# Where the radial network's matmuls stand in a two-tile software pipeline (graph attention, Trainium2)

## What was changed

It moves the three layers of the radial network within a pair of steps, and reorders DVE and ACT around them. No instruction of the steady steps is added or removed but waits.

PE: `z1` of pair k+2 is split. Its first half stands after the transposes of the even step, its second after those of the odd step, each before `aggregate`. `z2(k+1)` stands in the even step after the values. `radial(k+1)` stands in the odd step between `a_ps` and `v_ps`. The wait for `rads` moves from before the transposes to before the aggregate; waits for `h1` and `h2` are new.

DVE: in even steps `mark` comes before `accumulate`. In odd steps `scale_rad` comes before `sil`, and the softmax piece after it. Two softmax pieces move a step later: the backward scan from step 3 to 4, the rest of that from 4 to 5.

ACT: `second` and the second part of `prepare_hotT` go to the odd step before silu, `first` to the odd step after silu; the first part (now `measure`) stays in the even step.

```diff
 # DVE, softmax pieces
-                    elif j == 3:
+                    elif j == 4:
                         dve.tensor_tensor_scan(bwd[:, :][:, ::-1], pen[:, 1:TE + 1][:, ::-1], shifted[:, :][:, ::-1], -BIG, ALU.add, ALU.max).then_inc(s_soft, 1)
...
-                    elif j == 4:
+                    elif j == 5:
                         dve.wait_ge(s_soft, k + 4)
...
 # DVE, step
                         dve.wait_ge(s_xT, t + 1)
+                        if j % 2 == 0:
+                            dve.wait_ge(s_rads, t // 2 + 1)
                         dve.tensor_tensor(msgT[:, j % 2], xT_ps[:, :], rads[:, j % 4], ALU.mult).then_inc(s_msg, 1)
                     if group(g - 1) and j == 14:
                         soft(g - 1, j)
-                    if there(t - LAG):
-                        accumulate(*later(g, j, -LAG))
                     if j % 2 == 0:
                         if there(t + 2 - LAG):
                             mark(*later(g, j, 2 - LAG))
-                    elif there(t + 1 - LAG):
-                        weigh(*later(g, j, 1 - LAG))
-                    if group(g - 1) and j != 14:
-                        soft(g - 1, j)
+                        if there(t - LAG):
+                            accumulate(*later(g, j, -LAG))
+                        if group(g - 1) and j != 14:
+                            soft(g - 1, j)
+                    else:
+                        if there(t - LAG):
+                            accumulate(*later(g, j, -LAG))
+                        if there(t + 1 - LAG):
+                            weigh(*later(g, j, 1 - LAG))
+                        if there(t + 1):
+                            scale_rad(*later(g, j, 1))
                     if there(t):
                         dve.wait_ge(s_sil, t + 1)
                         dve.scalar_tensor_tensor(sil[:, j % 8], a_ps[:, :], 0.25, sil[:, j % 8], ALU.mult, ALU.add).then_inc(s_al, 1)
-                        if j % 2 and there(t + 1):
-                            scale_rad(*later(g, j, 1))
+                    if j % 2 and group(g - 1):
+                        soft(g - 1, j)
...
 # ACT, step
-                    if there(t) and j % 2 == 0:
-                        k = t // 2
-                        if k + 1 < NPAIR:
-                            second(k + 1)
-                        if k + 2 < NPAIR:
-                            first(k + 2)
+                    if j % 2 and there(t + 1):
+                        second((t + 1) // 2)
+                        prepare_hotT(*later(g, j, 1))
...
                         act.activation(sil[:, j % 8], a_ps[:, :], ACT.Silu, bias=ba[:, :]).then_inc(s_sil, 1)
+                    if j % 2 and there(t + 3):
+                        first((t + 3) // 2)
...
-                    if there(t) and j % 2 == 0 and there(t + 2):
-                        prepare_hotT(*later(g, j, 2))
+                    if j % 2 == 0 and there(t + 2):
+                        measure(*later(g, j, 2))
...
 # PE
-                def z1(k):
+                def z1(k, r):
                     u = k % (UA // 2)
-                    pe.wait_ge(s_attr[u], 64 * (k // (UA // 2)) + 64)
-                    for r in range(2):
-                        last = pe.matmul(z_ps[:, 0, CE * r:CE * (r + 1)], lhsT=w1[:, r], rhs=attr[:, 2 * u:2 * u + 2].rearrange("p i e -> p (i e)"),
-                                         start=True, stop=True)
-                    last.then_inc(s_z1, 1)
+                    if r == 0:
+                        pe.wait_ge(s_attr[u], 64 * (k // (UA // 2)) + 64)
+                        need(pe, s_h1, k)
+                    product = pe.matmul(z_ps[:, 0, CE * r:CE * (r + 1)], lhsT=w1[:, r], rhs=attr[:, 2 * u:2 * u + 2].rearrange("p i e -> p (i e)"),
+                                        start=True, stop=True)
+                    if r:
+                        product.then_inc(s_z1, 1)
...
                 def radial(k):
+                    pe.wait_ge(s_h2, k + 1)
...
                     if there(t):
-                        if j % 2 == 0:
-                            pe.wait_ge(s_rads, t // 2 + 1)
                         pe.wait_ge(s_gath[j % U], 64 * (4 * g + j // U) + 64)
...
                         last.then_inc(s_xT, 1)
+                        if there(t // 2 * 2 + 4):
+                            z1(t // 2 + 2, q)
+                        if q == 0:
+                            pe.wait_ge(s_rads, t // 2 + 1)
...
                         pe.matmul(a_ps[:, :], lhsT=wa[:, :], rhs=msgT[:, q], start=True, stop=True).then_inc(s_a, 1)
+                        if q and there(t + 1):
+                            need(pe, s_run, 2 * (t - LAG) + 2)
+                            radial((t + 1) // 2)
                         need(pe, s_vout, t)
...
                         last.then_inc(s_v, 1)
-                        if q:
-                            k = t // 2
-                            need(pe, s_run, 2 * (t - LAG) + 2)
-                            if k + 1 < NPAIR:
-                                radial(k + 1)
-                            if k + 2 < NPAIR:
-                                z2(k + 2)
-                            if k + 3 < NPAIR:
-                                z1(k + 3)
+                        if q == 0 and there(t + 2):
+                            z2(t // 2 + 1)
```

More of the change, by code:

```diff
@@ L1209, in second, with measure, prepare_hotT @@
                     act.activation(h2[:, :], z_ps[:, 1, :], ACT.Silu, bias=b2[:, :]).then_inc(s_h2, 1)
-                def prepare_hotT(g, j):
-                    t = G * g + j
-                    k = t // 2
+                def measure(g, j):
+                    k = (G * g + j) // 2
                     act.wait_ge(s_rows[k % 2], 80 * (k // 2) + 80)
                     act.activation(apart[:, :, :], rows_bc[:, k % 2, :, 0:REL_W].bitcast(bf16), ACT.Square, bias=row_below[:, :]).then_inc(s_apart, 1)
-                    act.wait_ge(s_apart, k + 2)
-                    need(act, s_D, t - 2)
+                def prepare_hotT(g, j):
+                    act.wait_ge(s_apart, (G * g + j) // 2 + 2)
                     act.activation(hotT[:, j % 4:j % 4 + 2].rearrange("p n (i e) -> p (n i) e", i=2), apart[:, :, :], ACT.Relu, bias=1.0, scale=-1.0).then_inc(s_hotT, 1)
@@ L1246, in step @@
                         act.activation(drop[:, :], drop[:, :], ACT.Exp).then_inc(s_exp, 1)
-                    if there(t) and j % 2 == 0 and there(t + 2):
-                        prepare_hotT(*later(g, j, 2))
+                    if j % 2 == 0 and there(t + 2):
+                        measure(*later(g, j, 2))
                 act.activation(row_below[:, :], row_number[:, :], ACT.Copy, scale=-1.0).then_inc(s_apart, 1)
                 act.wait_ge(s_apart, 1)
+                measure(0, 0)
+                prepare_hotT(0, 0)
                 first(0)
@@ L1253, in _ @@
                 first(1)
-                prepare_hotT(0, 0)
                 stream(act, step)
@@ L1361, in step @@
                         last.then_inc(s_v, 1)
-                        if q:
-                            k = t // 2
-                            need(pe, s_run, 2 * (t - LAG) + 2)
-                            if k + 1 < NPAIR:
-                                radial(k + 1)
-                            if k + 2 < NPAIR:
-                                z2(k + 2)
-                            if k + 3 < NPAIR:
-                                z1(k + 3)
+                        if q == 0 and there(t + 2):
+                            z2(t // 2 + 1)
                         if there(t + 1):
                             dst_part(*later(g, j, 1))
-                z1(0)
-                pe.wait_ge(s_h1, 1)
+                for r in range(2):
+                    z1(0, r)
+                z1(1, 0)
                 z2(0)
-                z1(1)
-                pe.wait_ge(s_h2, 1)
+                z1(1, 1)
                 radial(0)
-                pe.wait_ge(s_h1, 2)
-                z2(1)
-                z1(2)
                 dst_part(0, 0)
```

## The computation

```
h       = relu(layernorm(x))
message = (h @ w_src + b_src)[src] + (h @ w_dst)[dst]            # [E, 128]
rad     = silu(silu(edge_attr @ w1 + b1) @ w2 + b2) @ w3 + b3     # [E, 128], inner width 64
message = (message * edge_weight * rad) @ w_sep + b_sep           # [E, 8 heads, 16 + 16]
alpha   = smooth_leaky_relu(first 16);  value = last 16
score   = sum(alpha * alpha_dot);  att = softmax of score over the edges of one dst
out     = x + segment_sum(value * att, dst) @ w_proj + b_proj
```

## The kernel as it stood

| what | value |
|---|---|
| median of three runs | 5225.42 us (5225.09 to 5227.14) |
| the profiled execution | 5225.56 us, its span 5223.8 us |
| 406.48 to 4986.53 us, 50 groups: length | 4580.05 us |
| PE busy in it | 4481.20 us |
| DVE busy | 3494.67 us |
| ACT busy | 2554.91 us |
| POOL busy | 3384.00 us |
| granted TensorE clock in it | 1.00 |
| share of the DMA engines in it | 0.66 |
| POOL, 290 to 420 us, before the first aggregates: 99 gathers | 96.0 us busy, 35.5 us idle |
| 4986.53 to 5103.70 us, drain of the lag: PE busy, clock | 73.33 us, 0.71 |

### One profiled run, no edit

One profiled execution on the slowest core, in us unless ns is written; L12 is line 12 of the kernel. 1 busy time (PEld: TensorE's weight loads), 2 busy tenths in 40 slices (PEclk: granted clock), 3 DMA queues, 4 the chain that ended last, 5 costly groups with the idle time before them and its releaser, 6 DMA issues. The chain is left out here.

```text
span 5223.8 us, 92056 instructions
## 1 busy us (share of the span) xinstructions
PE 4870.1 (93%) x28995; PEld 3532.0 (68%) x28995; DVE 3883.1 (74%) x6981; ACT 2757.9 (53%) x3939; POOL 3649.5 (70%) x3491
## 2 busy tenths in 40 slices
PE   3589999999999999999999999999999999999975
PEld 2456777777776777777777777777767777777754
DVE  6547777777777777777777777777777777777777
ACT  2455555555555555555555555555555555555511
POOL 2377777777777777777777777777777777777716
PEclk9799999999999999999999999999999999999975
DMA  6666666666666666666666666666666666666625
GB/s 186 188 194 197 203 194 206 199 200 203 197 205 196 204 201 198 204 196 204 199 200 203 199 202 197 202 201 200 203 200 199 195 205 202 202 198 203 198 67 156
DMA packets 889678, 1019.19 MB, mean 195 GB/s; under 512 B 161780, under 2 KB 778008, under 8 KB 888863
## 3 DMA queue, kind: packets, MB, share of 16 engines
q1 hardware_dynamic: 758843, 774.32, 46.2%
q0 software_dynamic: 108784, 223.44, 16.6%
q10 hardware_dynamic: 21556, 15.50, 1.1%
HBM read 863.59 MB, written 152.34 MB: 194 GB/s over the span
## 5 line engine op out<-in xcount | busy, mean ns | idle before, releaser
L1056 POOL DMA_INDIRECT gath<-msg_src,idx x3328 | 3506.5, 1054 | 1271.3 <-issue 1103.6
L1241 ACT ACTIVATE sil<-a_ps,ba 128x512 f32<-128x512 f32 x832 | 572.5, 688 | 1315.7 <-PE a_ps L1355 1308.3
L1360 PEld LDWEIGHTS v_ps<-wv,msgT 128*128 128x128 f32 x6656 | 863.6, 191 | 416.3 <-issue 260.2
L1176 DVE TENSOR_TENSOR msgT<-xT_ps,rads 128x512 f32<-128x512 f32 x832 | 572.6, 688 | 654.0 <-PE xT_ps L1340 650.9
L1355 PE MATMUL a_ps<-msgT,wa 128*128 128x512 f32 x1664 | 931.1, 641 | 116.1 <-DVE msgT L1176 115.8
L1295 PE MATMUL rad_ps<-wval,hot 128*128 128x136 f32 x6656 | 930.1, 284 | 37.9 <-DVE wval L1147 34.6
L1360 PE MATMUL v_ps<-wv,msgT 128*128 128x128 f32 x6656 | 880.9, 275 | 0.0
L1295 PEld LDWEIGHTS rad_ps<-wval,hot 128*128 128x128 f32 x6656 | 847.9, 194 | 43.3 <-DVE wval L1147 38.4
L1190 DVE SCALAR_TENSOR_TENSOR sil<-a_ps,sil 128x512 f32<-128x512 f32 x832 | 568.0, 683 | 190.7 <-ACT sil L1241 182.4
L1284 PE MATMUL xT_ps<-hotT,win 128*128 128x256 f32 x3328 | 643.1, 315 | 0.0
L1123 DVE SCALAR_TENSOR_TENSOR rads<-rad_ps,b,rows_bc 128x1024 f32<-128x1024 f32 x416 | 532.4, 1280 | 127.7 <-PE rad_ps L1273 127.2
(11 more groups left out here) (234 smaller groups left out, 4496.9 us busy)
## 6 DMA issues: line engine op xcount, KB each, us to landing
rows_bc<-edge_rows SPq DMA_DIRECT2D x416, 768.0 KB
win<-msg_dst SPq DMA_DIRECT2D x1664, 128.0 KB
sums<-run SPq DMA_DIRECT2D x416, 272.0 KB
attr<-in_edge_attr_t SPq DMA_DIRECT2D x1664, 32.0 KB
gath<-msg_src,idx POOLq DMA_INDIRECT x3328
msg_dst<-dst_parts SPq DMA_DIRECT2D x98, 128.0 KB, 2.1
pen_g<-pen_rows SPq DMA_DIRECT2D x208, 32.1 KB
mask_g<-mask_rows SPq DMA_DIRECT2D x208, 32.0 KB
```

The lines of the kernel that those rows point to most:

```text
L1056: pool.indirect_dma_start(gath[:, u, s], None, msg_src, bass.IndirectOffsetOnAxis(ap=idx[:, j // 8, at:at + 1], axis=0)).then_inc(s_gath[u ...
L1176: dve.tensor_tensor(msgT[:, j % 2], xT_ps[:, :], rads[:, j % 4], ALU.mult).then_inc(s_msg, 1)
L1241: act.activation(sil[:, j % 8], a_ps[:, :], ACT.Silu, bias=ba[:, :]).then_inc(s_sil, 1)
L1360: last = pe.matmul(v_ps[:, s * P:(s + 1) * P], lhsT=msgT[:, q, s * P:(s + 1) * P], rhs=wv[:, :], start=True, stop=True)
```

## A guess before measuring

PE was taken to set the pace, stalled by DVE's `msgT`. Per group 2.22 − 1.06 − 0.16 = 1.00 us, times 50, plus 7 (start) and 5 (drain), is 62: 5225.4 to 5163 us, range 5100 to 5220.

## Measured

Faster: a run takes 2.5% less time than it did.

The changed kernel takes 5094.18 us (5090.51 to 5095.04, four runs), the kernel before 5225.26 beside it: a ratio of 0.9747 (0.9733 to 0.9761), 131 us less. The forecast was 62 less, 5163, with a range down to 5100. The direction held, and so did the mechanism in the main; the gain was twice as large as forecast.

A forecast was written before the change was run, and what follows sets the result against it.

The forecast's parts named there:

- the stalls into steps 3 and 11: PE waiting for `msgT` twice a group, 0.71 and 1.51 us; forecast to go, 2.22 us a group.
- the one large stall: Step 9, odd, with the softmax scan on DVE: PE forecast to wait 0.68 us for `msgT`.
- T0: Start of a step's alpha product on PE, from which the forecast counts times in us.
- the cover of `mark`: DVE, even steps: `mark` runs under PE's aggregate; losing that was to cost at most 1.13 us, with 2.4 to spare.
- Rival 5: Odd step: `radial`'s weight load exposed by its wait for `accumulate`, 0.184 us a pair; 5232, up to 5310; chance 0.12.
- Rival 3: Groups: the gathers become the bound, a group stays near 91 us; 5195 to 5215; chance 0.08.
- Rival 4: Odd steps: stalls only move, three softmax pieces each late by 0.7 us; 5208 to 5226; chance 0.13.
- Rival 1: Groups: all DVE stalls go; 5102 or 5110, reach 5100 to 5135; chance 0.17.
- `z2` as the alpha product, which has the same shape, 0.96: PE, even step: price of the moved `z2`, taken as the alpha product's 0.96 us.
- the new order costs on PE beyond that: PE, pair of steps: extra for a new boundary and neighbours, 0.02 us a pair, between zero and 0.184.
- take-over price of 0.17: PE, odd step: 0.17 us for going over to 64-row tiles, putting `radial` at T0 + 1.13.
- three late amounts: Steps 1, 5 and 9: `msgT` late for PE by 0.15, 0.23 and 0.68 us, 1.06 a group.

The follow-up runs named there:

- before_dve_order: Kernel before the change with DVE's part alone (`mark` first in even steps, two softmax pieces one step later), `scale_rad` not moved: 5179.53 us, ratio 0.9912.
- z1_behind_aggregate: Changed kernel with step 9's softmax scan moved to step 8 and the odd half of `z1` behind the aggregate: 5040.3 us, ratio 0.9648.
- late_accumulate: Changed kernel with an added, unused comparison on DVE before `accumulate` in each odd step: 5264.52 us, ratio 1.0076.
- before_z1_split: Kernel before the change with only `z1` split, its halves before the aggregates: 5251.63 us, ratio 1.0050.
- scan9_in_8: Changed kernel with the softmax scan of step 9 moved to the end of step 8's piece: 5058.25 us, ratio 0.9681.
- before_z1_split_wait_later: Kernel before the change with `z1` split before the aggregates and the wait for `rads` moved to before the aggregate: 5133.55 us, ratio 0.9825.
- radial_z2_behind_values: Changed kernel with `radial` and `z2` both back behind the values in the odd step, `z1` still split: 5132.9 us, ratio 0.9825.
- z2_odd_behind_values: Changed kernel with `z2` alone back in the odd step, behind the values: 5087.3 us, ratio 0.9740.

## Afterwards

### Why the forecast was right and wrong

**Right.** PE set the pace, and the stalls into steps 3 and 11 came from the short even step together with DVE's order in it (before_dve_order alone takes 0.65 of their 2.22 us); both are gone. The lengths of the new steps were forecast within 0.09 us, the one large stall that stays at the right step. The rows of DVE gave its chain in odd steps to 0.02 us a link. The even step 10 has less room than forecast: PE could have its operand at T0 + 4.90 and not 4.60, and wants it at 4.99, because step 9's stall takes away the cover of `mark`.

That the odd step came out at its 5.34 is luck: `radial` comes 0.13 sooner than forecast, the destination part follows the values after 0.91 and not 0.81, and the half of `z1` adds 0.41 and not 0.39. Rival 5, `radial`'s wait, sat at the right place: it costs 0.05 a pair (z1_behind_aggregate) and would cost 0.4 if `accumulate` came 0.4 later (late_accumulate). Rival 3 didn't come: PE waited for no gather. Rival 4 neither. Rival 1 (5100 to 5135) is nearest to what came, and too slow at its fast end.

**Wrong: two terms of the sum, both too pessimistic, and one left out.**

1. *PE's price of the moved pieces: "`z2` as the alpha product, which has the same shape, 0.96", and +0.02 a pair for what "the new order costs on PE beyond that".* Measured for the pair: −0.07 and not +0.02, 0.09 × 8 × 50 = 36 us. The step failed where it took prices from old neighbours and put the lower bound at about nothing. By steps it is the even one that came out short, 4.98 for 5.07: `z2` adds (0.89 + 0.46 + 0.87) − (0.81 + 0.56) = 0.85 there, not 0.96.

What the runs show: both the alpha product of the odd step and `z2` took about 0.10 us more before, when their weights weren't loaded ahead of them, and no list of waits says so. In the earlier trace rows `msgT` ends 0.05 before PE starts; that was so in odd steps without a stall too. The weight load of the alpha input stands behind the same wait, so it couldn't run ahead; `z2` stood behind `radial` with its 64-row tiles, and its load didn't run ahead either (whether the load alone or the change of tile shape costs these 0.10 isn't separated). Timeline of the weight loads, first of the kernel before in a step without stall, then of the changed one:

```profile
2998.42 0.30 PEld L1355 LDWEIGHTS a_ps<-msgT,wa 128*128 128x128 f32 x2
3001.43 0.30 PEld L1268 LDWEIGHTS z_ps<-h,w 128*128 128x128 f32 x2 [0.76 <-issue]
```

```profile
3001.15 0.31 PEld L1367 LDWEIGHTS a_ps<-msgT,wa 128*128 128x128 f32 x2
3002.27 0.30 PEld L1283 LDWEIGHTS rad_ps<-h,w 64*128 64x128 f32 x4 [0.81 <-DVE run L1169]
3009.43 0.30 PEld L1277 LDWEIGHTS z_ps<-h,w 128*128 128x128 f32 x2
```

In the kernel before, the load starts with its matmul (2998.42) and the values follow after 0.96. With half of `z1` between transposes and aggregate, `msgT` is early and the load starts 0.12 ahead (3001.15, matmul 3001.27). Where the values follow directly, the distance is then 0.86: in the odd steps of before_z1_split (3010.97 to 3011.83) and in step 10 of scan9_in_8. `z2` starts with its load before (3001.43) and 0.11 behind it now (3009.43, matmul 3009.54). The even steps of the changed kernel gain nothing at the alpha product: it still takes 0.96 in plain even steps, in steps 2 and 10 because `msgT` comes only 0.05 before its use, in steps 0, 4, 8 and 14 with the operand ready 0.9 to 2.1 before, but a product in tiles of another shape just ahead.

I had weighed a rule of the Trainium skill ("TensorE: Matmul & The Clock Gate", Part 2): weight loads are pulled ahead of matmuls in flight, and by its formula a load of 128 columns takes an estimated 107 ns. The 0.10 us and the lead of 0.11 agree with it; the loads in the rows are longer, 0.30 for two. I had applied it only to the load that the change puts under a wait, and not to the ones that it frees.

The runs split the pair, in steps without stalls:

| what moves | us a pair | read from |
|---|---|---|
| alpha product of the odd step, its load ahead | −0.10 | before_z1_split: alpha product to values 0.96 to 0.86 |
| the rest of splitting `z1` | −0.04 | before_z1_split_wait_later: pair 10.41 to 10.27 in all |
| `z2` no longer behind `radial` | −0.10 | radial_z2_behind_values to z2_odd_behind_values: `z2` to destination part 0.56 to 0.46 |
| `radial` behind the alpha product | +0.15 | the same two: alpha product to the next 0.86 to 1.00 (0.05 of it the wait), values to the next 0.98 to 0.99 |

Together −0.09, 10.41 to 10.32.

2. *"At the take-over price of 0.17 `radial` starts at T0 + 1.13."* It starts at 1.00, so each of the three late amounts is about 0.13 smaller or gone (in step 5 the softmax piece is 0.10 shorter besides): 0.60 in place of 1.06 a group, 0.46 × 50 = 23 us. The 0.17 was the difference of two distances behind the values, 0.98 and 0.81, and doesn't carry over to a place behind the alpha product: there `radial` follows after 1.06 where the alpha product's load isn't ahead (step 11 of z2_odd_behind_values), and after 1.00 where it is.

3. *Left out:* step 14 took 0.14 more than the other even steps and isn't late any more: 7 us.

Together 36 + 23 + 7 = 66 of the 69 us by which the 50 groups came out faster than forecast. The range was too tight below because all three went one way, and the bounds for PE's new order had no real gain in them.

### What to carry to other kernels

An engine that never idles in the list of waits can still pay at each wait: if the operand arrives only just in time, the weight load behind the same wait isn't ahead. Look at how long before its use the operand is done, also where no stall is shown. And when work moves, ask what its old place covered: the split of `z1` alone, without the one moved wait, is slower than no change.

Two engines that take turns need steps only as even as the chain of the other one asks: with even steps of 4.13 or of 4.98 us the time was the same within 7 us, since each left one stall of about 0.5 us a group.

### What was not expected of the hardware

The distance from the alpha product (two records of 512 columns, full clock) to the values has two levels, 0.96 and 0.86 us, and it is 0.86 where the weight load of the alpha product started 0.11 us ahead of it. The exception is step 12, 0.94 with the load ahead, behind the transposes of the softmax weights. After a product with 32-column tiles (scores) the load wasn't ahead and it was 0.96 even when `msgT` had long been there (3007.69 to 3008.65, `msgT` over 1.56 before).
